# Reordering the prologue and pairing the maxima in a two-layer transformer kernel

**Profiler page.** How to read it: one execution, slowest core, us unless ns; L and a number is a source line. 1 busy time by engine, 2 the same in 40 slices (tenths; PEclk the granted TensorE clock), 3 DMA queues, 4 the chain that set the end, 5 groups by cost and what they waited for, 6 DMA issues and landing times.

```text
span 1394.9 us, 20421 instructions
## 1 busy us (share of the span) xinstructions
PE 1152.1 (83%) x6774; PEld 615.6 (44%) x6774; DVE 1112.2 (80%) x2347; ACT 846.9 (61%) x1315; POOL 265.8 (19%) x337
## 2 busy tenths in 40 slices
PE   1838888888488988665888888888998999999998
PEld 1512222222266765321111111112576878777786
DVE  7687877784789976668999999997787777787876
ACT  3316666667332232342777777777876878787875
POOL 8140000000000110050000000022132333233323
PEclk9959999999779999875999999999999999999999
DMA  7011111110000000010011011000001111212120
GB/s 202 1 38 30 36 36 33 33 31 7 2 1 0 1 1 0 1 32 19 22 26 29 22 28 28 20 18 6 34 31 61 34 59 31 62 31 61 31 69 23
DMA packets 61232, 42.91 MB, mean 31 GB/s; under 512 B 41063, under 2 KB 50282, under 8 KB 58954
## 3 DMA queue, kind: packets, MB, share of 16 engines
q1 hardware_dynamic: 61130, 41.63, 12.0%
HBM read 23.83 MB, written 1.18 MB: 18 GB/s over the span
## 4 chain that ended last, share of the span: by engine, by line
PE 52%; DVE 29%; issue 9%; ACT 7%; SPq 1%; DMA 1%; POOL 0%; DVEq 0%; ACTq 0%; POOLq 0%
PE PS L584 14%; PE PS L550 10%; DVE NMA L1385 9%; PE PS L735 4%; PE PS L867 4%; PE PS L869 4%; PE PS L868 4%; DVE HML L1753 3%; ACT HMH L1230 3%; ACT XH L1227 2%; DVE NMB L1385 2%; PE PS L565 2%; DVE X L1541 2%; PE PS L727 1%; DVE PROD L1497 1%
## 5 line engine op out<-in xcount | busy, mean ns | idle before, releaser
L1037 ACT ACTIVATE PB<-PS 128x1024 f32<-128x1024 f32 (+1 forms) x448 | 404.2, 931 | 168.4 <-PE PS L565 100.9
L550 PE MATMUL PS<-KT,QT 64*128 64x512 bf16 (+3 forms) x896 | 175.3, 382 | 137.8 <-DVE NMA L1385 89.1
L1385 DVE TENSOR_REDUCE NMA<-PS 128x1 f32<-128x512 f32 x384 | 247.4, 686 | 36.0 <-PE PS L550 30.4
L1753 DVE TENSOR_TENSOR HML<-XH,HMH 128x512 fp32r<-128x512 f32 x256 | 198.8, 791 | 80.6 <-ACT HMH L1230 74.4
L584 PE MATMUL PS<-PB,VA 128*32 128x512 f32 (+3 forms) x1792 | 252.7, 562 | 0.2 <-ACT OT L1051 0.2
L550 PEld LDWEIGHTS PS<-KT,QT 64*128 64x128 bf16 x896 | 50.6, 93 | 390.6 <-DVE NMA L1385 172.6
L1227 ACT ACTIVATE XH<-PS,B 128x512 f32<-128x512 f32 x256 | 182.3, 712 | 40.1 <-PE PS L869 40.0
L1230 ACT ACTIVATE HMH<-PS,B 128x512 fp32r<-128x512 f32 x256 | 183.7, 718 | 0.0
L1385 DVE TENSOR_REDUCE NMB<-PS 128x1 f32<-128x512 f32 x256 | 164.9, 686 | 10.7 <-PE PS L550 10.6
L2009 POOL TENSOR_TENSOR hT<-hT,HX 128x512 f32<-128x512 f32 x64 | 96.6, 1509 | 269.0 <-DVE HX L1762 268.9
L565 PE MATMUL PS<-QT,KT 64*128 64x512 bf16 (+3 forms) x896 | 144.0, 359 | 2.8 <-ACT PB L1037 2.4
(11 more groups left out here) (264 smaller groups left out, 1572.9 us busy)
## 6 DMA issues: line engine op xcount, KB each, us to landing
PB<-chosen SPq DMA_DIRECT2D x16, 1024.0 KB, 4.8
KT<-KP SPq DMA_DIRECT2D x192, 32.0 KB, 2.0
QT<-QP SPq DMA_DIRECT2D x192, 32.0 KB, 2.0
hT<-OT SPq DMA_DIRECT2D x64, 32.0 KB
X<-in_L_attn_x SPq DMA_DIRECT2D x2, 512.0 KB, 5.3
CSV<-in_rope SPq DMA_DIRECT2D x1, 1024.0 KB, 5.6
W<-in_L_ffn_W SPq DMA_DIRECT2D x1, 1024.0 KB, 6.9
W<-in_L_ffn_W SPq DMA_DIRECT2D x4, 256.0 KB, 7.0
```

The costliest lines, as they stand in the source:

```text
L550: mm(PS[:, banks[a], 0:w], QT[64 * a:64 * a + 64, r, P * i:P * i + P], KT[64 * a:64 * a + 64, r, 512 * c:512 * c + w], start=True, stop=Tr ...
L1037: A(PB[:, 2 * (j % 2) + half, :, q0:512], PS[:, 2 * (n % 2):2 * (n % 2) + 2, q0:512], ACT.Exp, scale=scale)\
L1385: V.tensor_reduce(dst[:, v % 2, a, i:i + 1], PS[:, bank, 0:w], AX.X, ALU.max).then_inc(s[f"mx_reduced{l}"], 1)
L1753: V.tensor_tensor(HML[:, at, :], HMF[:, f, :], HMH[:, at, :].bitcast(F32), ALU.subtract).then_inc(s["g_lo"], 1)
```

**Starting point.**

| what | value |
|---|---|
| time, median of 3 | 1396.97 us (1396.22 to 1397.16) |
| profiled execution | 1397.08 us, its span 1394.9 us |
| VectorE / TensorE / ScalarE / GpSimd busy | 1112.2 / 1152.1 / 846.9 / 265.8 us |
| first tile of the first projection on TensorE | at 52.09 us |
| first maxima tile of the first attention | at 80.48 us |
| granted TensorE clock in 80 to 100 us, 100 to 200 us | 0.50, 0.94 |
| 700 to 900 us (second attention): VectorE reduces | 302 |

**Reference program.**

```
mod = (silu(c) @ wmod).reshape(B, 6, 1, -1)          # shifts, scales and gates, both layers
ga  = (2*(ga >= 0) - 1) * maximum(abs(ga), 0.25)     # the same for gb
h = layernorm(x) * (1 + ca) + sa
x = x + ga * causal_rope_attention(h)                # layer 0
h = layernorm(x) * (1 + cb) + sb
x = x + gb * latent_attention_and_8_experts(h)
h = layernorm(x) * (1 + ca1) + sa1
q, k, v = h@Wq.T + bq, h@Wk.T + bk, h@Wv.T + bv      # layer 1: full attention
k3, v3 = k@Wks.T + bks, v@Wvs.T + bvs                # per head
scores = (q@k.T + (q@Wqs.T + bqs) @ cross(k3, v3).T) * temp
x = x + ga1 * (softmax(scores) @ v @ Wo.T + bo)
x = x + gb1 * four_rounds_of_top_2_of_4_experts(layernorm(x) * (1 + cb1) + sb1)
```

**Change tried.** First, the prologue. Loads are split in three: `first` (identity, c, the three weights Wq, Wk, Wv of layer 0, the modulation weights of layer 0), `small` and `later`. The second half of x and the rotary table go between the first two. TensorE starts with three transposes and the modulation columns of layer 0; the tokens' normalisation, transposes and copies run group by group beside it and inside the projection. GpSimd fills KT and QT with two broadcast copies over all 128 partitions in place of eight memsets over 32 partitions.

The other five weight transposes, the spread matrices and the gate rows of layer 0 come among the 20 maxima steps that precede the first exponentials; W3 and the modulation of layer 1 come among the last 14 granules of the first attention. VectorE's work on the gate rows, BD, BSX, the causal mask and the casts goes to GpSimd. W1 and W2 of the last feed-forward are loaded at the start of the second attention's queue, since their memory now holds the first weights.

Second, the second attention. Both heads' maxima tiles lie in a pair of banks (3 and 4, or 5 and 6) and one reduce takes both. Banks 0 to 2 are a ring of single score tiles, so an exponential covers one head (128x512) and there are two per granule; the last 18 granules, where no maxima are left, take both heads in one again, in banks 0 to 3. The order of scores and maxima inside a pair of granules changes too.

```diff
+        first(IDF, io["consts"][:, C_ID:C_ID + P])
+        first(CT[:, l, :], ...)
+        for n, w in enumerate(["L0_attn_Wq", "L0_attn_Wk", "L0_attn_Wv"]):
+            first(WN[:, n, :], io[w])
+        first(WMOD[:, 0, :], io["L0_wmod"])
...
+            tokens(0)
+            for dst, src in first_dmas: ...
+            tokens(1)
+            sp.dma_start(CSV[:, 0:2 * S], io["rope"]...)
+            for dst, src in small_dmas: ...
...
+            pe.wait_ge(s["first_loaded"], NFIRST)
+            for n in range(3):
+                last = tr(PS[:, 2, P * n:P * n + P], WN[:, n, :], IDF)
+            last.then_inc(s["weights_transposed"], 1)
+            pe.wait_ge(s["silu_ready"], 1)
+            columns(0, 3, 0)
...
+                def first_weights(q):
+                    if q == 1:
+                        pe.wait_ge(s["small_loaded"], NSMALL)
+                        for n in range(5):
+                            last = tr(PS[:, n // 4, P * (n % 4):P * (n % 4) + P], WN[:, 3 + n, :], IDF)
+                        last.then_inc(s["weights_transposed"], 1)
+                    if q == 3:
+                        mm(PS[:, 6, 0:10], ...)
+                        mm(PS[:, 6, 10:10 + HD + 1], ...).then_inc(s["rep_ready"], 1)
+                    if q in (5, 7):
+                        pe.wait_ge(s["masks_ready"], 1)
+                        rows(0, (q - 5) // 2, 2 + (q - 5) // 2)
+                def second_weights(left):
+                    if left == 14: ...      # W3, BAB in bank 7
+                    if left == 12: ...      # columns(1), BVO in bank 7
+                    if left in (10, 8):
+                        rows(1, (10 - left) // 2, 4 + (10 - left) // 2)
...
+                def single(task):
+                    k = single_at[task]
+                    if k >= 3:
+                        before = single_tasks[k - 3]
+                        if before[0] == "s":
+                            pe.wait_ge(s["exp_done1"], 2 * before[1] + before[2] + 1)
+                        else:
+                            pe.wait_ge(s["nm_copied1"], before[1] + 1)
+                    return k % 3
...
+                    if l == 1:                                   # max_pair
+                        k = (v * nch + n) // 2
+                        if k >= 2:
+                            pe.wait_ge(s["mx_reduced1"], k - 1)
+                        for a in range(2):
+                            last = mm(PS[:, 3 + 2 * (k % 2) + a, 0:w], ...)
+                        last.then_inc(s["mx_full1"], 1)
+                        return
...
+                        if l == 1 and half == 0:                 # after scores(u, g)
+                            maxima(q)
+                            turns(q)
+                            maxima(q + 1)
+                        elif l == 1:
+                            turns(q)
...
+                        for a in range(2):                       # ScalarE, exp(u, g)
+                            act.wait_ge(s["st_full1"], 2 * n + a + 1)
+                            A(PB[:, 2 * (j % 2) + half, a, :], PS[:, single_at["s", n, a] % 3, :], ACT.Exp).then_inc(s["exp_done1"], 1)
...
+                            dve.wait_ge(s["mx_full1"], k + 1)    # VectorE, reduce(v, n)
+                            V.tensor_reduce((NMA, NMB)[c][:, v % 2, :, i], PS[:, 3 + 2 * (k % 2):5 + 2 * (k % 2), :], AX.X, ALU.max)\
+                                .then_inc(s["mx_reduced1"], 1)
...
+                    if l == 0 and v == 0:                        # GpSimd, after the split of unit v
+                        spread_products()
+                    if l == 0 and v == 1:
+                        final_rows(0)
+                    if l == 0 and v == 2:
+                        output_weights(0)
+                        latent_weights()
+                    if l == 0 and v == 3:
+                        gated_experts()
```

More of the change, by code:

```diff
@@ L316, in build, with exps, first @@
             small_tasks.append((seq, {t: k for k, t in enumerate(seq)}))
+        single_tasks = []
+        for q in range(AHEAD[1]):
+            if maxima_known(len(sched[1][0]), q) is not None:
+                single_tasks += [("nm", maxima_known(len(sched[1][0]), q))]
+        LAST = U * len(sched[1][0]) - 18
+        for n in range(LAST):
+            single_tasks += [("s", n, 0), ("s", n, 1)]
+            if maxima_known(len(sched[1][0]), n + AHEAD[1]) is not None:
+                single_tasks += [("nm", maxima_known(len(sched[1][0]), n + AHEAD[1]))]
+        single_at = {t: k for k, t in enumerate(single_tasks)}
+        def exps(n):
+            return 2 * min(n, LAST) + max(0, n - LAST)
         block = ctx.enter_context(nc.Block())
-        small_dmas, later_dmas = [], []
+        first_dmas, small_dmas, later_dmas = [], [], []
+        def first(dst, src):
+            first_dmas.append((dst, src))
         def small(dst, src):
@@ L325, in later @@
             later_dmas.append((dst, src))
[L327 to L330, removed]
+        first(IDF, io["consts"][:, C_ID:C_ID + P])
         for l in range(2):
-            small(CT[:, l, :], io[f"L{l}_c"].rearrange("b k -> k b"))
-            small(WMOD[:, l, :], io[f"L{l}_wmod"])
+            first(CT[:, l, :], io[f"L{l}_c"].rearrange("b k -> k b"))
+        for n, w in enumerate(["L0_attn_Wq", "L0_attn_Wk", "L0_attn_Wv"]):
+            first(WN[:, n, :], io[w])
+        first(WMOD[:, 0, :], io["L0_wmod"])
+        small(CST[:, C_ID + P:C_END], io["consts"][:, C_ID + P:C_END])
+        for n, w in enumerate(["L0_attn_Wo", "L1_attn_Wq", "L1_attn_Wk", "L1_attn_Wv", "L1_attn_Wo"]):
+            small(WN[:, 3 + n, :], io[w])
+        small(WMOD[:, 1, :], io["L1_wmod"])
         for n, w in enumerate(["L1_attn_Wks", "L1_attn_Wvs"]):
@@ L422, in _ @@
                     sp.wait_ge(s["pool_init"], POOL_INIT)
+                else:
+                    sp.wait_ge(s["rows_final"], 2)
+                    sp.dma_start(W1[:, :, :], io["L1_ffn_W1"].rearrange("e h f -> h e f")).then_inc(s["experts_loaded"], 16)
+                    for e in range(E1):
+                        sp.dma_start(W2[:, e, :, :], io["L1_ffn_W2"][e].rearrange("(c p) h -> p c h", p=P)).then_inc(s["experts_loaded"], 16)
                 for u in range(3):
@@ L469, in _ @@
[L469 to L474, removed]
@@ L485, in _, with columns, rows @@
-            last.then_inc(s["mod_ready"], 1)
-            pe.wait_ge(s["mod_final"], 1)
-            pe.wait_ge(s["mod_rows_copied"], 1)
+            def columns(l, bank, at):
+                for n, piece in enumerate((0, 1, 3, 4)):
+                    last = mm(PS[:, bank, at + 2 * n:at + 2 * n + 2], WMOD[:, l, P * piece:P * piece + P], SC2[:, l, :], start=True, stop=True)
+                last.then_inc(s["mod_ready"], 1)
+            def rows(l, b, bank):
+                mm(PS[:, bank, :], SCB[:, l, b, :], WMOD[:, l, 2 * P:6 * P], start=True, stop=True).then_inc(s["rows_psum"], 1)
@@ L489, in each, with transpose_group @@
+            pe.wait_ge(s["silu_ready"], 1)
+            columns(0, 3, 0)
             def each(g):
                 return g + 1
[L492 to L501, removed]
+            def transpose_group(l, g):
+                pe.wait_ge(s["ln_xhat"], G * l + g + 1)
+                if g >= 2:
+                    pe.wait_ge(s[f"hT_copied{l}"], g - 1)
+                for t in range(GT):
+                    last = tr(PS[:, g % 2, P * t:P * t + P], XH[:, GT * g + t, :], IDF)
+                last.then_inc(s[f"hT_psum{l}"], 1)
@@ L507, in project @@
                     bank = 2 + k % 6
+                    if l == 0 and x == "kr" and g + 1 < G:
+                        transpose_group(0, g + 1)
                     pe.wait_ge(s[f"hT_copied{l}"], g + 1)
@@ L561, in scores @@
                     r, n = u % RING, u * ng + g
+                    if l == 1 and n >= LAST:
+                        if n == LAST:
+                            pe.wait_ge(s["mx_reduced1"], U * ng)
+                            pe.wait_ge(s["nm_copied1"], U)
+                        pe.wait_ge(s["exp_done1"], exps(max(n - 1, LAST)))
+                        for a in range(2):
+                            last = mm(PS[:, 2 * (n % 2) + a, :], KT[64 * a:64 * a + 64, r, P * j:P * j + P],
+                                      QT[64 * a:64 * a + 64, r, 512 * half:512 * half + 512], start=True, stop=True)
+                        last.then_inc(s["st_full1"], 1)
+                        return
+                    if l == 1:
+                        banks = [single(("s", n, a)) for a in range(2)]
+                        for a in range(2):
+                            mm(PS[:, banks[a], :], KT[64 * a:64 * a + 64, r, P * j:P * j + P],
+                               QT[64 * a:64 * a + 64, r, 512 * half:512 * half + 512], start=True, stop=True).then_inc(s["st_full1"], 1)
+                        return
                     if n >= 2:
@@ L598, in attention @@
                     turns(q)
```

(114 more changed lines are left out.)

245 lines of the change are left out of this document (108 added, 137 removed).

**Predicted.** The prediction took VectorE to bound the second attention. From 1397 us it took 21 us net for the prologue and moved work and 20 us for the second attention: 1356 us, 1336 to 1374 us in 8 of 10 cases.

**Effect.** Change in run time: -3.1%.

The changed kernel takes 1353.65 us (median of 4, 1352.36 to 1354.33) against 1397.07 us of the kernel before: 43.4 us less, ratio 0.9688 with a 95% interval of 0.9672 to 0.9705. The profiled execution took 1353.33 us, its span is 1351.5 us.

A forecast was written before the change was run, and what follows sets the result against it.

The forecast's parts named there:

- The main cause: Prologue: projection starts at about 19 us, not 52.1, and first maxima at 48, not 80.5; 32 us less.
- What the moved work gives back: Moved prologue work costs about 6 us ahead of the first exponentials and about 5 us at the first attention's end.
- the part up to the second projection: Prologue gain of 32 us less what the moved work costs later: net 21 us less.
- The second attention: Second attention, bound by VectorE: 0.08 us less a granule over 240 granules, 20 us less.
- the price of the paired reduce: Second attention: a PSUM read of 1024 elements takes about 1.24 us, with overlap 1.19 us a granule.
- the shorter lead of three banks: Second attention: TensorE's ring of three banks gives it less lead, with 1 us of value products between.

**Why the prediction was right in sum and wrong in its parts.**

**The main cause, forecast about rightly.** The largest part of the 43.4 us is the prologue: the first projection was said to start at about 19 us and starts at 16.99 instead of 52.09 us, the first maxima matmul was said to come at 48 and comes at 46.95 instead of 80.48 us, 33.5 us earlier. With the second attention put back as before, the kernel still took 1365.66 us, 31.4 us less than the kernel before; some 26 us of that are the 33.5 us less what the moved work costs later, the rest is the missed term below. What each part of the new prologue is worth (the split loads, the tokens group by group, the moved products) was not tested apart.

**What the moved work gives back, set too high.** About 6 us were put on the steps ahead of the first exponentials and 5 us on the end of the first attention. How far the changed kernel is ahead of the kernel before at the same event tells what they cost: the lead falls from 33.5 us at the first maxima matmul to 30.3 us when the first unit's result is copied, so the first cost 3.2 us, and from 36.2 us at the 14th result to 32.6 us at the 16th, so the second cost 3.6 us; 0.9 us more goes before the second projection, where the lead is 31.7 us. In the end of the first attention I had put some 8 us of TensorE. By the start times around them the moved pieces take 1.7 (W3), 1.3 (the columns and the last product for W3) and twice 1.06 us (row products), 5.1 us in all: two row products had taken 3.65 us together in the prologue, and they take 1.12 us each in that stage, at the full clock. In the steps ahead of the first exponentials, at a granted clock of 0.50, they take 2.08 and 2.07 us; TensorE is busy 6.0 us more there (17.20 against 11.22), and the steps last 3.6 us longer (29.52 against 25.95), so the rest went into time in which TensorE had waited.

**A term that was missed.** The change also turns TensorE's order in the first attention, and the prediction has no term for it. In four of the twelve granules of a unit the scores now come ahead of the maxima matmul and fill its wait for VectorE; a unit takes 15.08 us and not 15.51, and the lead grows from 30.3 to 36.2 us over 13 units. With this order alone put back the kernel took 1358.81 us, 5.2 us more. The changed order had been read as a matter of the second attention alone. This and the two costs set too high are why the part up to the second projection gave 31 us and not 21.

**The second attention, set too high, and evenly spread where it is not.** The step was 0.08 us a granule over 240 granules, 20 us. Measured: 12.0 us, the difference between the changed kernel (1353.65 us) and the one with the second attention put back (1365.66 us). By the lead over the kernel before it is 10.7 us up to the last feed-forward (31.7 to 42.4), in three parts:
- The 24 maxima steps ahead of the first scores gained 9.6 us, 0.40 a granule (31.7 to 41.3). The granted clock there is 0.50 and a pair of maxima matmuls lasts 0.61 us. With three single banks the next pair could start only once the first of two reduces was over, so a step took 1.46 us with 0.17 us of VectorE idle; with two pairs of banks the matmuls end well ahead and the step is the reduce itself, 1.13 us. These 0.33 us in 24 steps are 7.9 of the 9.6 us; the rest was not taken apart.
- The granules with scores gained 4.1 us in all (41.3 to 45.4), some 0.02 each: a unit takes 20.99 us instead of 21.33.
- The end lost 3.0 us (45.4 to 42.4). Six granules there have no maxima any more but still use the three single banks. Before the change, five exponentials of both heads followed each other in 4.77 us as soon as the reduces were over; now four granules take 5.09 us and two more 3.41 us before both heads are taken in one again. That is 8.5 us for six granules where the kernel before took 5.8.

Timeline of the kernel before in these steps ahead, and then of the kernel after:

```profile
617.30 1.29 DVE L1385 TENSOR_REDUCE NMA<-PS 128x1 f32<-128x512 f32 x2 [0.17 <-PE PS L550]
...
618.14 0.61 PE L550 MATMUL PS<-KT,QT 64*128 64x512 bf16 x2 [0.85 <-DVE NMA L1385]
...
618.76 1.29 DVE L1385 TENSOR_REDUCE NMB<-PS 128x1 f32<-128x512 f32 x2 [0.17 <-PE PS L550]
```

```profile
586.19 1.22 DVE L1508 TENSOR_REDUCE NMB<-PS 128x2 f32<-128x1024 f32 x1
...
586.33 0.61 PE L591 MATMUL PS<-KT,QT 64*128 64x512 bf16 x2 [0.52 <-DVE NMA L1508]
...
587.32 1.22 DVE L1508 TENSOR_REDUCE NMA<-PS 128x2 f32<-128x1024 f32 x1
```

Why only 0.02 us a granule: the price of the paired reduce was right (1.24 forecast, 1.22 measured, one every 1.13 to 1.15 us), but the bound moved from VectorE to a loop of ScalarE and TensorE that the new banks made. Scores have three single banks instead of two pairs, so the second head's scores wait for an exponential of the granule before, and all value products stand between those scores and the next: 0.59 (exponential) + 0.15 (to TensorE's start) + 0.32 (scores) + 1.0 (value products) + 0.48 (next scores to the next exponential) = 2.54 us for two granules, where VectorE needs 2.28. The end of the attention shows it first: with no reduces and no maxima matmuls left, two granules still take 2.54 us (four of them from the exponential at 915.24 us to the one at 920.33), so neither VectorE nor the pairs of maxima banks hold the stage. Two edits of this loop show it as well. With the two bank waits taken apart, so that the value products start 0.09 us earlier after the exponential, the period fell by 0.09 us and the kernel took 1340.95 us, 11.7 of the 12.7 us less in the second attention. With value products of half the columns in six of eight steps (work left out) it fell to 2.42 us and the kernel took 1341.01 us, where the loop through the three banks alone, 1.22 us a granule, takes over. The prediction had named the shorter lead of three banks and took 0.08 us a granule for it instead of 0.14, but it did not follow the loop round.

That the sum, 41 us forecast and 43.4 measured, is so close is luck: one part was 10 us too low and the other 8 us too high.

The Trainium skill, Perfetto Trace Analysis, Optimizing Scalar/DVE Operations, gives an overhead of about 125 ns for a DVE instruction on PSUM and says that grouping can help if the engine is saturated. The trace agrees with the first: two single reduces took 1.25 us (the pairs that start at 699.42 and 700.67 us in the kernel before), one paired reduce 1.13, so 0.12 us went with one instruction. For the second, the engine was saturated before (3.0 us idle ahead of its reduces in 200 us) and no longer is once the instructions are grouped (17.9 us).

**What to carry to other kernels.**

When an instruction of the engine that sets the pace is made cheaper by giving it more PSUM banks, ask which work gave them up: follow one round of the next loop, wake-ups and everything that stands in line on TensorE included, and take the larger of that and the new cost. Waits for several buffers placed ahead of several instructions are worth taking apart whenever the instructions lie in such a loop; here that alone took the kernel from 1353.65 to 1340.95 us, with 11.7 us of it in the stage of the loop. And read every changed condition of an order in the diff for each stage that it reaches; a reorder of four granules in twelve was worth 5.2 us.

**What the runs showed of the hardware.**

Matmuls of 128 rows and 32 columns in four different quarters of the columns share their time: four took 1.07 us, two of them 1.05 us, and issuing four as two and two cost the kernel 58 us (1411.6 against 1353.65 us), 64.2 us by the trace of the stage alone. Shorter columns do shorten them (256 in place of 512: 0.64 us). The Trainium skill, TensorE: Matmul & The Clock Gate, Part 3: Packing small matmuls, says that tiles at different positions of the array run concurrently; the trace agrees, by these 1.07 and 1.05 us.

The same stage of the same instructions, ahead of any edited line, ran 7.7 us apart in the profiled executions of two kernels, those with the new prologue and the old second attention, with full and with shortened value products. Over three stretches of 20 us from 460 to 520 us TensorE's granted clock was 0.91, 0.91 and 0.83 in the slower one, which had short drops to the lower level (1.2 GHz), and 1.00 (2.4 GHz) in the other. What made the drops stay away is open. A gain of a few us in a total is safer when the trace also shows it in the stage that was edited.
